# Twenty unread bfloat16 products at the head of TensorE's queue

**Trace summary.** How to read it: one execution, slowest core, us unless ns; L and a number is a source line. 1 busy time by engine, 2 the same in 40 slices (tenths; PEclk the granted TensorE clock), 3 DMA queues, 4 the chain that set the end, 5 groups by cost and what they waited for, 6 DMA issues and landing times.

```text
span 339.5 us, 10665 instructions
## 1 busy us (share of the span) xinstructions
PE 302.1 (89%) x3724; PEld 190.8 (56%) x3730; DVE 281.0 (83%) x646; ACT 234.4 (69%) x373; POOL 202.9 (60%) x443
## 2 busy tenths in 40 slices
PE   0889789999999999998999999999999998777874
PEld 0566555665556655665666656567664553354553
DVE  7777789977888997888788899887799773999992
ACT  1236854566679677776766767677757689999993
POOL 6643978734676666465738486556555531558455
PEclk9999999999999999999999999999999999999998
DMA  6762040001123122113130302021011202120022
GB/s 212 247 218 87 0 126 17 2 3 64 35 81 97 28 74 63 38 45 116 48 93 20 111 19 67 18 68 64 18 49 56 74 16 69 48 65 33 17 73 99
DMA packets 22452, 22.72 MB, mean 67 GB/s; under 512 B 6144, under 2 KB 18048, under 8 KB 22400
## 3 DMA queue, kind: packets, MB, share of 16 engines
q1 hardware_dynamic: 22400, 22.04, 20.3%
HBM read 15.61 MB, written 6.42 MB: 65 GB/s over the span
## 4 chain that ended last, share of the span: by engine, by line
PE 41%; issue 14%; DVE 9%; POOL 8%; ACT 8%; DMA 4%; SPq 1%; POOLq 0%; ACTq 0%; DVEq 0%
PE ps L1122 7%; PE ps L1146 5%; PE ps L1179 5%; PE ps L1103 4%; PE ps L1214 4%; ACT p L1725 4%; DMA rz_all<-rz_kept 3%; PE ps L1078 3%; PE ps L1166 3%; DVE max L2176 2%; PE ps L1151 2%; POOL xs L729 2%; PE ps L1227 1%; ACT wide_rows L1762 1%; PE ps L1189 1%
## 5 line engine op out<-in xcount | busy, mean ns | idle before, releaser
L1725 ACT ACTIVATE p<-ps 128x1024 f32<-128x1024 f32 x64 | 64.3, 1022 | 31.7 <-PE ps L1151 31.4
L2176 DVE TENSOR_REDUCE max<-ps 128x4 f32<-128x1024 f32 x64 | 77.0, 1217 | 11.1 <-PE ps L1122 10.5
L1146 PE MATMUL ps<-q,k 32*128 32x256 f32 x512 | 64.0, 397 | 0.3 <-ACT p L1725 0.3
L1122 PE MATMUL ps<-k,q 32*128 32x512 f32 x256 | 63.2, 626 | 0.8 <-ACT p L1725 0.3
L2169 DVE TENSOR_REDUCE max<-ps 128x8 f32<-128x1024 f32 x32 | 38.7, 1218 | 11.2 <-PE ps L1078 10.3
L615 POOL TENSOR_SCALAR_AFFINE_SELECT p<-p 128x1024 f32<-128x1024 f32 x32 | 35.4, 1112 | 18.9 <-ACT p L1677 18.9
L1146 PEld LDWEIGHTS ps<-q,k 32*128 32x128 f32 x512 | 40.6, 184 | 10.8 <-DVE max L2176 3.7
L1677 ACT ACTIVATE p<-ps 128x1024 f32<-128x1024 f32 x32 | 32.1, 1023 | 11.9 <-PE ps L1108 11.7
L1078 PE MATMUL ps<-k,q 32*128 32x256 f32 x256 | 34.5, 440 | 0.6 <-ACT q L1665 0.3
L1179 PE MATMUL ps<-p,v 128*32 128x256 f32 x512 | 32.7, 383 | 0.6 <-ACT p L1725 0.6
L1103 PE MATMUL ps<-q,k 32*128 32x128 f32 x512 | 30.4, 301 | 1.3 <-ACT max_t L1671 1.1
(11 more groups left out here) (134 smaller groups left out, 674.2 us busy)
## 6 DMA issues: line engine op xcount, KB each, us to landing
kv_in<-in_kv SPq DMA_DIRECT2D x16, 256.0 KB, 3.2
u_kept<-u SPq DMA_DIRECT2D x16, 256.0 KB, 2.2
k<-in_kv SPq DMA_DIRECT2D x32, 64.0 KB
wide_rows<-in_w SPq DMA_DIRECT2D x4, 512.0 KB, 7.8
rz_all<-rz_kept SPq DMA_DIRECT2D x16, 128.0 KB
uz<-u_kept SPq DMA_DIRECT2D x32, 64.0 KB
out<-xs SPq DMA_DIRECT2D x16, 128.0 KB, 1.7
xs<-in_x SPq DMA_DIRECT2D x1, 768.0 KB, 5.8
```

What stands on the lines that cost most here:

```text
L1122: pe.matmul(ps[:, at + m, :], q1[rows, b % Q_BUFS, f * P:(f + 1) * P], k1[rows, n, :, :].rearrange("p e l -> p (e l)"), start=True, stop=True,
L1146: pe.matmul(ps[:, at + m, e * D:(e + 1) * D], k1[rows, n, e, k * P:(k + 1) * P], q1[rows, b % Q_BUFS, :], start=(e == 0), stop=True, skip_ ...
L1725: act.activation(p1[:, k, h * HALF:(h + 1) * HALF, :, :].rearrange("p i e q -> p (i e q)"), wide(at).rearrange("p m c -> p (m c)"), ACT.Ex ...
L2176: dve.tensor_reduce(max1[:, f, h * HALF:(h + 1) * HALF, :].rearrange("p i e -> p (i e)"), wide(at).rearrange("p m (e k) -> p (m e) k", k=D ...
```

**Timings so far.**

| | before |
|---|---|
| median of 3 runs | 339.94 us (339.51 to 340.96) |
| profiled execution, its own time | 341.23 us |
| its span | 339.5 us |
| TensorE products busy | 302.1 us (89%) |
| VectorE / ScalarE / GpSimd busy | 83% / 69% / 60% |
| granted TensorE clock, mean | 0.996 |

**Reference program.**

```python
x = x + _L0_xattn_ref(_layernorm(x, axis=-1), ctx_2048, ctx_2048)          # causal, 16 heads of 16
x = x + _L0_ffn_ref(_layernorm(x, axis=-1), base_w, base_b, router_w, ...)  # 8 experts, 2 chosen, LoRA
x = x + _L1_xattn_ref(_layernorm(x, axis=-1), ctx_2048, ctx_2048, gamma)   # over channels, 8 heads
x = x + _L1_ffn_ref(_layernorm(x, axis=-1), w1, w2, gamma)                 # quantised, 1024 hidden
```

**Patch.** A function `pulse` multiplies `ones_bf` with itself, repeated to 512 columns, into bank 1, and nobody reads the result. The first call waits for the fifth constant. Twenty calls stand ahead of `turn_q0(0, 1)`, whose first write to bank 1 starts the bank anew. Nothing else is changed.

```diff
+            def pulse(n, at):
+
+                claim(at)
+                if n == 0:
+                    pe.wait_ge(consts_ready, 5)
+                pe.matmul(ps[:, at, :], ones_bf[:, :], ones_bf[:, :].unsqueeze(1).broadcast_to([P, BANK // P, P]),
+                          start=True, stop=True, skip_group_check=True)
+
             def turn_q0(b, at):
                 if b == 0:
                     pe.wait_ge(consts_ready, CONSTS)
@@ -1262,6 +1270,26 @@
+            pulse(0, 1)
+            pulse(1, 1)
...
+            pulse(18, 1)
+            pulse(19, 1)
             turn_q0(0, 1)
             together(scores0(0, 1, 2))
             together(scores0(0, 0, 0))
```

More of the change, by code:

```diff
@@ L1263, in down @@
                 hold((at,), (y_scaled, b + 1))
+            pulse(0, 1)
+            pulse(1, 1)
+            pulse(2, 1)
+            pulse(3, 1)
+            pulse(4, 1)
+            pulse(5, 1)
+            pulse(6, 1)
+            pulse(7, 1)
+            pulse(8, 1)
+            pulse(9, 1)
+            pulse(10, 1)
+            pulse(11, 1)
+            pulse(12, 1)
+            pulse(13, 1)
+            pulse(14, 1)
+            pulse(15, 1)
+            pulse(16, 1)
+            pulse(17, 1)
+            pulse(18, 1)
+            pulse(19, 1)
             turn_q0(0, 1)
```

**Estimate beforehand.** The prediction took TensorE's pace to bound the first 30 us. Savings of 1.7, 1.1 and 1.5 us made 4.3 us, of which 2.9 us was kept, giving 337.0 us, range 335.0 to 340.1 us.

**Outcome.** Faster: a run takes 0.67% less time than it did.

| | before | with twenty products |
|---|---|---|
| median of 20 runs each | 340.13 us (338.86 to 341.33) | 338.32 us (334.77 to 341.49) |
| ratio, 95% interval | | 0.9933 (0.9916 to 0.995) |
| profiled execution, its own time | 341.23 us | 341.49 us |
| its span, mean granted clock | 339.5 us, 0.996 | 339.6 us, 0.975 |

The change makes the kernel faster by 0.5% to 0.7%, and it spreads the times: from 2.5 us between the fastest and the slowest before to 6.7 us. The ratio leaves out five of the twenty changed runs (340.51 to 341.49 us) as more than 1.5% above the fastest, though their low granted clock (0.97 to 0.98) is part of what the change does, and the profiled execution is one of them; by the medians of all runs the gain is 1.8 us, or 0.5%.

The account below looks back on a forecast made before the run.

Parts of the forecast that it names:

- That TensorE ran at half speed for the first 29 us: In the early work, TensorE runs at 1.2 GHz from 9.20 us to about 29 us, then at 2.4 GHz.
- That the products delay nothing: At the head, the twenty products begin at 1.60 us and end near 8 us, before the first real operand at 9.20.
- That the real work then runs at 2.4 GHz: After the head, the real work starts at 2.4 GHz, for savings of 4.3 us before losses.
- its strongest rival: TensorE falls back to 1.2 GHz before 9.20 us or in later gaps, or products end late: 340.5 us; same time 0.29.
- The sum of 4.3 us: Early stretch at 2.4 GHz: transposed scores 1.7 us, transposes 1.1 us, masks, scores and value products 1.5 us.
- the estimate of 1.5 us for masks, scores and value products: In the slow early stretch, these were estimated to save 1.5 us more at 2.4 GHz.
- the forecast 1.7 and 1.1: Early stretch: two batches' transposed scores save 0.84 us each, together 1.7; five groups of transposes 0.22 each, 1.1 us.
- The discount from 4.3 to 2.9 us: In the early work, scores wait for key loads and VectorE's maxima keep their pace, so 2.9 of 4.3 us is kept.
- That the lead lasts to the end: After the early work, queues run in fixed order with TensorE about 89% busy, so the lead should last.

**Why the prediction was right in its direction and too high in its gain.**

The change puts twenty unread bfloat16 products into TensorE's idle time ahead of the first real work. The forecast was 337.0 us, between 335.0 and 340.1, faster; measured were 338.32 us against 340.13.

- **That TensorE ran at half speed for the first 29 us: right.** The page of before prints a full granted clock there, but four bfloat16 transposes took 0.61 us at 24.98 us and 0.39 us at 30.35 us. With the clock held up, four such transposes took 0.40 us at 21.62 us. The Trainium skill, page "TensorE: Matmul & The Clock Gate", section "What's actually happening", says "the default state is throttled, and activity releases the throttle". This kernel's traces agree, with 0.66 us for the first two transposes without products ahead of them and 0.41 us with them.
- **That the products delay nothing: right.** They ran from 1.66 to 7.80 us, and the first transposes started at 9.21 us against 9.20 before.
- **That the real work then runs at 2.4 GHz: the step that failed.** It starts there, but does not stay. In the profiled execution the granted clock fell just before 12 us, after TensorE had waited 1.41 us for the first batch and 1.44 us for the first keys, and came back just before 29 us, about when the slow stretch of the kernel before ends. The prediction named a fall back to 1.2 GHz in idle time as its strongest rival, at 340.5 us, and gave it too little weight: eighteen of the twenty runs have a mean granted clock of 0.99 or less.
- **The sum of 4.3 us for a clock that stays: near in its total, by luck.** With both early waits filled by more such products the kernel took 335.87 us against 340.64, ratio 0.9871 (0.9829 to 0.9912), which is 4.4 us. But one term was mis-sized, the estimate of 1.5 us for masks, scores and value products. From the first transposes to those that stood at 31.12 us in the kernel before, TensorE's own work took 12.3 us in that kernel's trace instead of 19.8, 7.5 us less. The transposed scores gave 1.6 us of it and the transposes 1.2 us, near the forecast 1.7 and 1.1; the masks, scores and value products gave about 4 us.
- **The discount from 4.3 to 2.9 us: a real loss, but not the one that decided.** It was put to key loads and VectorE's pace in the early work. There, with both early waits filled and the clock held, about 2 of the 7.5 us did go to waits or to the products that fill them, and 0.5 us to a later start; the lead was 5.0 us at 26.13 us. What is missing in the change itself, which gained 1.8 us by the medians, is the clock's fall, and its size varies from run to run: 334.77 and 335.86 us in the two runs with a mean granted clock of 0.996 or more, 338.37 to 341.49 us in the six with 0.98 or less.
- **That the lead lasts to the end: right in part.** With both early waits filled, a lead of 5.2 us at the first `rz` transfer of the second attention was 5.7 us at the second store of the output. With later waits filled as well, it went from 5.1 to 3.8 us at a full clock, as TensorE waited twice for ScalarE, 1.38 and 0.69 us, against 0.87 us and none shown in the kernel before and none shown and 0.30 us with the early waits alone filled. So single executions differ by over 1 us at a full clock.

The main cause of the measured outcome: the products bring TensorE to 2.4 GHz some 20 us earlier, worth 4.4 us if kept, and in most runs the clock falls again in the early work, which takes back more than half. Over the traces of all changed kernels the lead at that first `rz` transfer shrinks with the time spent at a low clock: 5.2 and 5.1 us with none, 3.4 and 3.5 us with 7 us, 2.4 us with 10 and with 14 us, 1.2 and 0.1 us with 17 us. That TensorE's waits let the clock fall rests on the runs that fill them. With both early waits filled, three of four runs kept a mean granted clock of 1.000. With one of the two filled, the fall came later in the traces, at about 17 and 18.8 us, behind waits for the split maxima, and the times were 338.24 and 338.88 us beside 340.11. With the early waits and those later ones filled, all four runs kept a mean granted clock of 0.998 or more and took 336.28 us (ratio 0.9872, 0.982 to 0.9924). But every filler also adds work, so whether the length of a wait or the amount of work around it decides is not shown. Nor is it shown why the clock outlasted waits of 0.57 and 0.77 us with both early waits filled and fell behind waits of that length with one.

The Trainium skill, page "TensorE: Matmul & The Clock Gate", section "A second HAM failure mode: psum-queue depth-cycling", tells of another kernel, in which short idle times between groups of products made the clock swing between its two levels. The trace with ten products in place of twenty shows such a swing: its granted clock fell just before 10 us, rose at 16.7 us, fell at 20.1 us and rose near 27 us.

The rival, that float32 products on a quarter of the array's rows do not keep the clock up, fell: forty-eight such products at the head, in place of the twenty, gave 0.41 us for the first transposes and 336.8 us (ratio 0.9881, 0.983 to 0.9932). They may do better than the twenty because they end at 8.80 us and leave a wait of only 0.66 us; the two were not set apart at equal ends.

**What to carry to other kernels.**

Read TensorE's clock from the durations of equal instructions early and late in the trace, and price an earlier rise by the real work that still lies in the slow stretch. Products that only raise the clock paid in full here when they filled the early waits too (335.87 us); with twenty at the head alone the rise was lost in most runs and the gain became a spread of 6.7 us. A lead won at the head of a chain of fixed queues can last to the last store, as 5.2 us did, or lose over 1 us at late waits, so follow it through the trace at several points. A sum that comes out right in its total deserves a check of its terms.

**What the runs showed of the hardware that was not expected.**

The granted clock is printed as full until the first change that the execution recorded, whatever the speed was: the page of before gives a mean of 0.996 although TensorE ran at half speed from 9.20 to about 29 us, and the changed kernel gives 0.975 in an execution that was slow for less of its work. So a mean granted clock compares two kernels only if both ran alike before their first record.

The clock can rise when the work that raises it is over, and need not fall in the wait behind it. Ten products at the head all took the slow 0.61 to 0.63 us (later ones of the twenty took 0.38 us), and yet after 3.10 us of idle time the first transposes took 0.41 us; the fall came 0.7 us into the work that followed.

The kernel before is not always slow early either. Two of nineteen of its runs in one set took 335.93 and 336.84 us, close to the kernel with its waits filled, and nine of 33 in the three sets have a mean granted clock of 0.985 to 0.99, so a fall is on record there too. Whether the clock had risen early by itself in those runs was not traced.
